# A scatter-sorted GNN layer with a mixture of experts: the third part's segment sums are added up in PSUM behind an identity product, and ScalarE copies them back

### Which function is being tuned?

```python
# 3125 nodes x 256, 53125 edges sorted by dst
def gnn(x, rbf_r, factor_r, sph_v0, sph_v1, ..., j, i):
    _x = x @ W_down + b_down
    l0_pair = _x[j] * rbf_r * factor_r                                  # 53125 x 64
    agg0 = segment_sum(l0_pair, i, N)
    agg1 = segment_sum(l0_pair[:, None, :] * sph_v1, i, N)              # 3 planes
    aggh = segment_sum(l0_pair[:, None, :] * sph_v0, i, N)              # 5 planes
    l0_node = _x * agg0 @ W_up0 + b_up0
    l1_node = sum(square(_x[:, None, :] * agg1 @ W_up1), axis=1)
    lh_node = sum(square(_x[:, None, :] * aggh @ W_uph), axis=1)
    h = silu(layernorm(concat(l0_node, l1_node, lh_node) @ W_n1 + b_n1))
    return h @ W_n2 + b_n2 + x
x = x + gnn(layernorm(x), edge_attr_64, edge_weight1, edge_attr3_5x1, edge_attr3_3x1, ..., dst, src)
x = x + moe(layernorm(x))        # gelu(x @ W1), 8 experts, the best one of each node
```

### What was edited?

For part 2, TensorE first waits for ScalarE's copy of the sum before it, then puts the stored sums of the tile from `agg` into the two banks by a product with the identity (two float32 products of 128 x 128 with 128 x 288), and the eight products of part 2 add up on them. ScalarE copies both banks to `agg`, as for part 1. VectorE's adds and their semaphore are gone. The list of when the sums are due is another as well: 5 or 6 per chunk all along, where it was 6 (chunks 12 to 17), 7 (18 and 19), 4 (20 to 24) and 5 (25).

```diff
-DUE_AT = dict(zip(range(LATE, CHUNKS + 1), (0, 6, 12, 18, 24, 30, 36, 43, 50, 54, 58, 62, 66, 70, 75)))
+DUE_AT = dict(zip(range(LATE, CHUNKS + 1), (0, 5, 11, 16, 22, 27, 33, 38, 44, 49, 55, 60, 65, 70, 75)))
...
             def copy_sums(n):
                 part, t = SUMS[n]
-                if part == 1:
+                if part:
                     act.wait_ge(s["sl_ps"], n + 1)
                     for k in range(2):
                         done = act.activation(agg[:, 4 * t + 2 * k:4 * t + 2 * k + 2, :, :].rearrange("p q s w -> p (q s w)"),
...
                 if part == 0 and t:
                     pe.wait_ge(s["sl_cp"], t)
                 if part == 2:
-                    if t:
-                        pe.wait_ge(s["sl_add"], 2 * t)
-                    else:
-                        pe.wait_ge(s["sl_cp"], NT)
+                    pe.wait_ge(s["sl_cp"], NT + t)
+                    for k in range(2):
+                        nc.tensor.matmul(ps[3 + k][:, 0:2 * BW], ident[:, :],
+                                         agg[:, 4 * t + 2 * k:4 * t + 2 * k + 2, :, :].rearrange("p q s w -> p (q s w)"),
+                                         start=True, stop=False, skip_group_check=True)
                 for q in range(4):
                     for h in range(2):
                         b = q + 4 * h
                         done = nc.tensor.matmul(ps[3 + q // 2][h * P:(h + 1) * P, q % 2 * BW:(q % 2 + 1) * BW],
                                                 sl_ring[n % SL_RING][0:CAPS[part], b, 0:P],
                                                 sl_ohs[n % 2][0:CAPS[part], b, :, :].rearrange("p k w -> p (k w)"),
-                                                start=(part == 2 or part == 0 and q % 2 == 0), stop=True, skip_group_check=True)
+                                                start=(part == 0 and q % 2 == 0), stop=True, skip_group_check=True)
                 done.then_inc(s["sl_ps"], 1)
...
-            def slot_add(n):
-
-                part, t = SUMS[n]
-                if part == 2:
-                    dve.wait_ge(s["sl_ps"], n + 1)
-                    dve.wait_ge(s["sl_cp"], t + 1)
-                    for k in range(2):
-                        row = agg[:, 4 * t + 2 * k:4 * t + 2 * k + 2, :, :].rearrange("p q s w -> p (q s w)")
-                        dve.tensor_tensor(row, row, ps[3 + k][:, 0:2 * BW], ALU.add).then_inc(s["sl_add"], 1)
...
                 for n in due(c):
                     slot_hot(n)
-                    if n:
-                        slot_add(n - 1)
-            slot_add(len(SUMS) - 1)
...
             dve.wait_ge(s["x_b"], NT)
+            dve.wait_ge(s["sl_cp"], 2 * NT)
             dve.wait_ge(s["sum_ps"], 1)
```

More of the change, by code:

```diff
@@ L287, in gnn_moe @@
             oh_ready rank_done rank_read base_ready base_set rel_v rel_ready near_ps abs_v pick_v gx_ps gx_read flds_v flds_a place_v rank_v pos_ready sum_in sum_ps spill_set
-            sl_oh sl_ohs sl_ps sl_cp sl_add x_b oh_w ohs_ready agg_ps agg_sb
+            sl_oh sl_ohs sl_ps sl_cp x_b oh_w ohs_ready agg_ps agg_sb
             nx_ready up_ps left_sb up_sb red_sb n1_ps n1_read ln_m ln_e ln_r ln_v sil_in tanh_out sil_out th_ps th_sb y_ps y_read
```

### What did one profiled run look like?

One profiled execution on the slowest core, in us unless ns is written; L12 is line 12 of the kernel. 1 busy time (PEld: TensorE's weight loads), 2 busy tenths in 40 slices (PEclk: granted clock), 3 DMA queues, 4 the chain that ended last, 5 costly groups with the idle time before them and its releaser, 6 DMA issues.

```text
span 1063.0 us, 19960 instructions
## 1 busy us (share of the span) xinstructions
PE 768.9 (72%) x6902; PEld 633.0 (60%) x6903; DVE 719.8 (68%) x1857; ACT 332.2 (31%) x772; POOL 494.6 (47%) x542
## 2 busy tenths in 40 slices
PE   3565673333577777676766379999999997399995
PEld 2453542222465666565545247888888886388884
DVE  5879759857688888888887577777877753422221
ACT  2123232122223322222210024555555545022221
POOL 0377677777777777767777101010101010144442
PEclk9995566555667666756565589999999999599998
DMA  8689367556644544443432311232322293345552
GB/s 262 185 204 258 104 156 202 156 146 178 170 118 108 139 131 119 130 117 103 133 91 76 106 38 58 73 110 73 96 87 95 74 359 152 100 149 174 172 175 70
DMA packets 113240, 144.74 MB, mean 136 GB/s; under 512 B 48383, under 2 KB 82613, under 8 KB 113015
## 3 DMA queue, kind: packets, MB, share of 16 engines
q1 hardware_dynamic: 72839, 80.92, 29.0%
q0 software_dynamic: 18880, 38.01, 11.5%
q10 hardware_dynamic: 21424, 24.56, 7.0%
HBM read 79.51 MB, written 64.53 MB: 136 GB/s over the span
## 4 chain that ended last, share of the span: by engine, by line
PE 58%; DVE 19%; issue 9%; POOL 8%; DMA 3%; ACT 2%; ACTq 0%; DVEq 0%; POOLq 0%; SPq 0%
PE bank L901 12%; PE bank L1138 10%; PE bank L1020 9%; POOL sorted_edges L516 7%; DVE arena L1310 4%; PE bank L984 3%; PE bank L993 3%; PE bank L962 3%; DVE work L1321 3%; PE bank L881 3%; PE bank L858 2%; PE bank L1128 2%; PE bank L1013 2%; PE bank L1044 2%; DVE work L1326 2%
## 5 line engine op out<-in xcount | busy, mean ns | idle before, releaser
L516 POOL DMA_INDIRECT sorted_edges<-work x416 | 405.2, 974 | 182.0 <-issue 126.9
L901 PE MATMUL bank<-recs,w_sb 80*64 80x144 f32 (+2 forms) x912 | 108.4, 413 | 62.6 <-DVE arena L1380 27.2
L901 PEld LDWEIGHTS bank<-recs,w_sb 80*64 80x64 f32 (+2 forms) x912 | 90.8, 203 | 77.4 <-issue 77.4
L528 POOL TENSOR_SCALAR v<-mv 128x2 f32<-128x2 f32 x27 | 10.5, 388 | 261.1 <-DVE mv L1580 223.6
L1138 PE MATMUL bank<-arena 128*128 x464 | 106.6, 384 | 0.0
L612 ACT ACTIVATE arena<-bank,from_p 128x1024 bf16<-128x1024 f32 x52 | 57.7, 1110 | 139.2 <-PE bank L831 122.4
L1020 PE MATMUL bank<-work,w_sb 128*128 128x128 f32 x800 | 99.3, 277 | 0.0
L1310 DVE TENSOR_SCALAR arena<-keys,arena 128x101 bf16<-128x101 bf16 x416 | 99.1, 330 | 0.1
L1020 PEld LDWEIGHTS bank<-work,w_sb 128*128 128x128 f32 x800 | 95.1, 192 | 1.2
L1138 PEld LDWEIGHTS bank<-arena 128*128 128x128 f32 x464 | 87.0, 192 | 11.6 <-issue 0.5
L858 PE MATMUL bank<-arena,uppb 128*128 128x101 bf16 x416 | 40.5, 265 | 72.7 <-DVE work L1321 72.7
(11 more groups left out here) (222 smaller groups left out, 1406.6 us busy)
## 6 DMA issues: line engine op xcount, KB each, us to landing
arena<-in_edge_rows SPq DMA_DIRECT2D x26, 584.0 KB, 4.6
sorted_edges<-work SPq DMA_DIRECT2D x8, 1850.0 KB
node_rows<-arena ACTq DMA_DIRECT2D x25, 512.0 KB, 4.7
arena<-in_L_ffn_Wd SPq DMA_DIRECT2D x8, 1024.0 KB, 14.4
arena<-sorted_edges SPq DMA_DIRECT2D x25, 296.0 KB, 4.2
sorted_edges<-work POOLq DMA_INDIRECT x416
w_sb<-sorted_edges SPq DMA_DIRECT2D x19, 296.0 KB
sorted_edges<-work SPq DMA_DIRECT2D x3, 1665.0 KB
```

The lines of the kernel that those rows point to most:

```text
L516: gp.indirect_dma_start(out=srt[:, :], out_offset=bass.IndirectOffsetOnAxis(ap=posi[:, c * CHUNK + t:c * CHUNK + t + 1], axis=0), in_=rec[ ...
L901: done = nc.tensor.matmul(ps[3 + q // 2][h * P:(h + 1) * P, q % 2 * BW:(q % 2 + 1) * BW], sl_ring[n % SL_RING][0:CAPS[part], b, 0:P], sl_o ...
```

### What were the times without the change?

| | |
|---|---|
| median of 3 runs | 1067.23 us (1065.8 to 1070.33) |
| the profiled execution | 1064.7 us, span 1063.0 us |
| busy, share of the span | PE 72%, DVE 68%, ACT 31%, POOL 47% |
| L901, the slot sums' products, on PE | 282.3 to 585.6 us |
| L1380, VectorE's adds | 50 of 447 ns (median), 466.5 to 586.5 us |
| L640, ScalarE's copies | in the same stage, up to the last sum of part 1 |
| 304 to 348 us: PE, DVE, ACT busy; PEclk | 32.89, 37.29, 13.29 us of 44; 0.69 |
| 481 to 502 us: PE, DVE, ACT busy; PEclk | 13.20, 18.10, 3.29 us of 21; 0.58 |
| start of the gathers (L881) of chunks 17, 20, 22, 25 | 385.8, 459.1, 502.0, 566.3 us |
| first load of the last stage (L449) | 593.49 us |

### Faster or slower?

The kernel now needs 0.59% more time.

| | before | changed |
|---|---|---|
| median of 20 runs each | 1068.13 us (1059.99 to 1076.72) | 1076.44 us (1065.64 to 1085.54) |
| ratio | | 1.0059, 95% interval 1.0034 to 1.0084 |
| profiled execution: time, span | 1064.7, 1063.0 us | 1068.24, 1066.5 us |
| mean granted clock of the profiled execution | 0.787 | 0.828 |
| start of the gathers of chunks 20, 21, 22, 25 | 459.1, 479.6, 502.0, 566.1 us | 445.5, 467.2, 494.2, 568.1 us |

The change makes the kernel slower by about 0.6%, some 6 us, where 23 us were forecast. The ratio leaves out executions more than 1.5% above the fastest of their kernel; the two medians, over all 20, lie 8.3 us apart. The profiled execution of the changed kernel took 1068.24 us against a median of 1076.44, so that its 3.5 us over the profile of before is less than the typical loss.

What follows compares the result with a forecast made beforehand. GpSimd's scatters were taken to bound the chunk loop, TensorE close behind; chunks 21 to 24 add 32.5 us, lighter chunks return about 7, chunk 25 costs 1: +26 at most, 23 taken, so 1090 us, between 1076 and 1100.

Steps and rivals of the forecast that it cites:

- the clock: TensorE's granted clock late in this stage, taken as 0.58 as before, with the eight products at 2.20 us.
- the sum priced: Adding up the extra time of chunks 18 to 25: +26 us at most, of which 23 us was taken.
- held by GpSimd's scatters: Chunk loop: 20.3 us for a chunk's 16 scatters against a period of 22.0 us; TensorE keeps about the same pace.
- nearly the same wait: TensorE's idle time between sums: 0.99 us behind VectorE's add, 0.89 us behind ScalarE's copy.
- 4.2 us: One sum of part 2 on TensorE: 2.2 + 1.1 + 0.9 us, instead of 3.19 us.
- counter-case: TensorE's clock returns, sums and identity products fit under GpSimd's pace: about 1060 us; faster by over 0.5% given 0.05.
- 1.1 us: Two identity products of 288 columns on TensorE, estimated as half the 2.20 us of eight of 144 columns.
- 29.5 us: Each of chunks 22 to 24: five sums, 21 us less the last wait, and 9.3 us for the rest.
- some 32 us: Chunk 21, which has a sum of part 1 besides its five of part 2: about 32 us.
- 32.5 us over GpSimd's pace: Chunks 21 to 24 exceed GpSimd's 22 us by 7.5 us three times and by 10 us once.
- less 7: Chunks 18 and 19, with fewer sums, give back the 4.9 us pause and some lead, about 7 us in all.
- plus 1: Chunk 25: its five sums end about with the last scatters, costing some 1 us more before the last stage.

### Why the prediction had the direction right and the size wrong

The prediction was 1090 us, 23 us slower; measured were 1076.44 us against 1068.13 us, with a ratio of 1.0059 (1.0034 to 1.0084), about 6 us. The median lies at the lowest edge of the range that was given, 1076 to 1100 us. The step that failed was the clock: the sum priced TensorE's work at the granted clock of before.

In what follows a chunk is 16 tiles of edges, and a sum of part 2 is what the change touches: eight products into two banks, 25 times, four or five in each chunk from 20 on with the old list of due sums and five in each from 21 on with the new one. The identity products are the two that the change puts ahead of the eight.

**What held.** The prediction had the loop held by GpSimd's scatters (20.3 us for the 16 of a chunk, against a period of 22.0 us) and TensorE just under it. The two are that close, but from chunk 20 on it is the other way round before the change: GpSimd waits 0.6 to 1.7 us for VectorE at each of chunks 21 to 25, and the chain of waits goes through TensorE's sums and VectorE's adds and not through the scatters. So time added to a sum there is paid. The prediction said that VectorE's add and ScalarE's copy leave TensorE nearly the same wait, so that moving the work frees nothing. They do: 1.00 us behind an add, 0.90 us behind a copy. It said that the identity products come on top on TensorE, and that this makes the kernel slower. With the products taken out, and the copies and the list kept, the kernel took 0.9985 of the time before (0.9945 to 1.0024), and with them 1.0059. The two intervals don't meet. **The main cause of the loss is the identity products on TensorE**, worth 0.0074 or about 7.9 us net between those two kernels (3 to 13 us by the intervals).

**What failed: the clock held at its value of before.** The sum priced the eight products at 2.20 us, the rate of the trace before, where the granted clock is 0.58 in this stretch. With the identity products the clock there is 1.00. The eight take 1.20 us and a sum of part 2 steps by 3.24 us, where the prediction had 4.2 us and the kernel before 3.19 us. So the products' own price, 1.14 us for each sum, is paid nearly whole by the eight products behind them, which lose about 1.0 us. That is where the missing loss of some 17 us went. The prediction had the clock's return as its counter-case, and put it down to the work being spread; it is the products that bring it. Nor did the counter-case's 1060 us follow: even at the full clock a chunk with five sums takes TensorE 23.8 us, and doesn't fit under 22. Every kernel that has the products has the high clock from 502 to 546 us: 1.00 with the old list, 0.92 and 1.00 with the products issued twice, 0.92 with the products cut in halves, and 0.90 and 0.89 with constant products put into the kernel before. Every kernel without them has the low one: 0.58 and 0.59 before, 0.66 with the list alone, 0.50 with the copies alone. The mean clock of whole executions says the same of all of them and not only of the profiled ones: 0.788 to 0.829 in the 48 of the changed kernel and the four others with added products, 0.749 to 0.787 in the 20 of the two without, and 0.754 to 0.794 in the 38 of the kernel before that ran beside them. The copies and the list are thereby ruled out as its cause. The Trainium skill, "TensorE: Matmul & The Clock Gate", section "What's actually happening", says that the throttled clock is the default and that activity releases it. These traces agree in direction: more work on TensorE with the same waits, and a higher clock.

**What was mis-sized: the product itself.** It was put at 1.1 us at the low clock, by columns against the eight products: 2 x 288 is half of 8 x 144. At the low clock it takes 2.19 us, double that; 1.14 us is its price at the full one. So two errors met in a number that looks right, which is luck: at the low clock a sum of part 2 takes 5.28 us and not 4.2 us. The comparison by columns fails because the eight go to 64 output rows each, and two such run side by side. With each identity product cut in two of 64 rows, the four took 0.99 us against 1.14 us for the two. The same page of the Trainium skill, Part 3, "Packing small matmuls", says that small products can be given tiles of the array of their own and then run concurrently in it; the 0.99 us agree.

**The chunks.** For chunks 22 to 24 the prediction had 29.5 us and for chunk 21 some 32 us. The starts of the gathers in the profile are 23.9, 23.8 and 26.2 us apart, and 27.1 us from chunk 21 to 22. From chunk 21 to chunk 25 that is 101.0 us against 86.5 us before, 14.5 us more, where the sum had 32.5 us over GpSimd's pace (and 32.5, less 7, plus 1 is 26.5 and not its 26, which changes nothing). In the quick stretches a chunk of 23.8 us is 1.8 us over the 22.0 us of before; in chunk 24 one whole sum ran at the lower clock and took 5.28 us. On the other side, TensorE reached the gathers of chunk 20 by 13.6 us earlier than in the profile before (445.5 against 459.1 us), where 7 us were forecast. Not all of that belongs to the lighter chunks: four kernels that are the same up to that point had those gathers at 454.5 to 459.6 us in their profiles, and two more with the old list at 462.8 and 467.2 us. The means of the five and the three are 8.1 us apart, near the forecast, but single profiles vary by more. GpSimd's long pause of 4.92 us went, and its pauses at the last three chunks grew from 3.79 to 10.35 us. The last stage then begins 2.4 us later.

**The price without the rebate.** With each product issued twice the kernel took 1.0245 of the time before, 19.9 us over the changed one: each sum steps by 0.97 us more, and the 20 in chunks 21 to 24 make 19.4 us, all of it paid. So theory and arithmetic of the critical path were sound for a product added at an unchanged clock.

**What stays open.** The list of due sums alone gave 1.003 (0.9995 to 1.0065), and the products with the old list 1.0049 (1.0015 to 1.0083): a share of the list in the loss can't be told from nothing. The steps of 3.24 us and 3.08 us explain about 3 us of the 7.9 us that the products cost; the rest is probably sums that still run at the lower clock, behind the 3 to 4 us of idle time at the start of a chunk, and then pay the product at its full 2.19 us. In the profile of the changed kernel 4 of the 25 sums step by 3.9 to 5.3 us, 5.7 us in all over 3.24 us each; with the products and the old list 6 of them do, 9.8 us in all; with constant products in the kernel before, 9 of them, 14 us in all, and that kernel lost 12.5 us. That the size fits is not a test: no run took these sums away by itself. What in the products' activity releases the clock isn't settled either, only that neither a full width of 128 output rows nor real data is needed.

### What carries over to other kernels?

When work is added to a TensorE that runs between the two clocks, price it at both levels, with the work already there repriced too, and give the case of the full clock a real chance: here 1.14 us of added products were nearly paid for by neighbours that went from 2.2 to 1.2 us. Moving an add from VectorE to an accumulation on TensorE frees nothing where the copy back leaves the same wait on the banks. And don't compare products by columns alone: two that write 64 output rows each may run in the time of one.

### What did the runs show of the hardware?

- Added products made the clock rise, and nearly kept the pace. In the kernel before, 23 of the 25 sums of part 2, bursts of 2.2 us with gaps of 1.0 us behind them, ran at the lower clock (0.57 to 0.59 from 481 to 590 us). With 50 more products, constant ones even, bursts of 2.3 us with gaps of 0.9 to 1.0 us ran at the full one (0.89 to 1.00 from 502 to 546 us), but for the first one or two behind an idle time of 3 to 4 us.
- The pair of 128 x 128 by 128 x 288 float32 products takes 1.14 us at the full clock and 2.19 us at half of it; eight of 128 x 64 by 128 x 144 take about 1.2 and 2.2 us.
- Four products of 128 x 64 by 128 x 288, into the two halves of the banks in turn, take 0.99 us at the full clock, less than the 1.14 us of two of 128 x 128 with the same columns.
- Whole executions of one kernel differ by more than the change: 1059.99 to 1076.72 us before. The same instructions reached the gathers of chunk 20 at 445.5 us in one profile and at 459.6 us in another, with the clock from 348 to 392 us at 0.81 and 0.65. A profile is one draw of these.
